# Audio tower on eight cores: the constant shift as a feature row, first products from PSUM, and another order of loads

### Which function is being tuned?

```python
h = _L0_tok_ref(x, ...)        # sign(x) convolved with sign(kernel), 3 taps, 250 -> 248 tokens, 64 channels, batch norm
h = h + attn(layernorm(h))     # 8 heads of 8
h = h + ffn(layernorm(h))      # gelu(x @ W1), softmax gate over 8 experts, the best expert's product

# attn: q, k, v from one projection, per head:
qgr, _ = jnp.linalg.qr(q)
kgr, _ = jnp.linalg.qr(k)
attn_grass = jnp.einsum('bhnd,bhmd->bhnm', qgr, kgr) ** 2 * grassman_scale
dots = jnp.einsum('bhnd,bhmd->bhnm', q, k)
attn_eucl = dots * scale
attn_riem = dots ** 2 * riem_scale
a = jnp.concatenate([attn_eucl, attn_riem, attn_grass], axis=1)
a = (a - bn_mean[:, None, None]) * inv + bn_beta[:, None, None]
a = jnp.einsum('oc,bcnm->bonm', conv_w, a) + conv_b[None, :, None, None]
a = jax.nn.softmax(a, axis=-1)
```

### Which lines change?

The constant shift of a head becomes a product of features: row 64 of the second feature tile is set to 1 on the q side and the k side, its mixing factor is the shift, and its twin (row 96) counts double. The bias of the exponential is then the negated row maximum itself. The first pair's products are taken by VectorE from PSUM, in the middle of the orthogonalisation; GpSimd's clearing moves to the first block, its other prologue work behind the orthogonalisation, the low part of w1 into slot 12. The expert bias is two float32r rows in place of three bfloat16 ones. x is loaded with two consecutive tokens per row of a tile, three pairs on the sync queue ahead of all packs and one on ScalarE's queue, and the packs are cut anew.

```diff
 PACKS = {
-    "urgent": (("ident", 128), ("chan", 4 * C), ("kconv", TAPS * C)),
-    "weights": (("wqk", 4 * C), ("qk_bias", 4 * C), ("bmask", H), ("dmask", D), ("eye8", D * D)),
+    "masks": (("ident", 128), ("bmask", H), ("dmask", D), ("eye8", D * D)),
+    "urgent": (("chan", 4 * C), ("kconv", TAPS * C)),
+    "weights": (("wqk", 4 * C), ("qk_bias", 4 * C)),
...
-    "halved": (("wf", V_END), ("w1", HID), ("wall", 2 * (E + E * C))),
+    "halved": (("wf", V_END), ("wall", 2 * (E + E * C))),
...
+            def load_x(eng, p):
+                eng.dma_start(xt[:, p].rearrange("p (b t) c -> p b (t c)", b=2),
+                              x[2 * p:2 * p + 2].rearrange("b (p t) c -> p b (t c)", t=2)).then_inc(x_in[p], 16)
...
-                    for p in range(NP):
-                        sp.dma_start(xt[:, p], x[2 * p:2 * p + 2].rearrange("b (t p) c -> p (b t) c", p=XT)
-                                     ).then_inc(x_in[p], 16)
-                    for pack in ("halved", "late"):
+                    for p in (0, 1, 3):
+                        load_x(sp, p)
+                    for pack in ("weights", "halved", "late"):
                         sp.dma_start(packed[pack][:], packs[pack]).then_inc(loaded[pack], 16)
...
-                    for pack in ("urgent", "weights"):
+                    for pack in ("urgent", "masks"):
                         act.dma_start(packed[pack][:], packs[pack]).then_inc(loaded[pack], 16)
+                    load_x(act, 2)
...
-                        act.wait_ge(ebias_ready, S + 1)
+                        act.wait_ge(nmax_ready, S + 1)
...
-                                                       ACT.Exp, bias=ebias[:, sp_, o:o + 1])
+                                                       ACT.Exp, bias=nmax[:, sp_, o:o + 1])
...
-                    def bias(S, sp_, u):
-                        pool.wait_ge(nmax_ready, S + 1)
-                        sh = shift_o[:, UH * u:UH * u + UH]
-                        gp.tensor_tensor(nms[:, sp_], nmax[:, sp_], sh, ALU.subtract).then_inc(nms_ready, 1)
-                        pool.wait_ge(nms_ready, S + 1)
...
-                        gp.tensor_tensor(ebias[:, sp_], nms[:, sp_], sh, ALU.add).then_inc(ebias_ready, 1)
+                    def fill_unit(n, tile):
+                        gp.memset(tile[UNIT_ROW:UNIT_ROW + 1], 1.0).then_inc(unit_row, 1)
+                        pool.wait_ge(unit_row, n)
...
                     def feature(count, k, q, par):
...
+                        if k in (T_Q3, T_K3):
...
+                            pool.wait_ge(side_free, count + 1)
+                            fill_unit(2 * q + (1 if k == T_Q3 else 2), fq[:, par, 1, :] if k == T_Q3 else kx[:, 2, :])
...
                     def prologue():
...
-                        product(2, fq[:, 0, 0, :], q2_raw, qa[:])
-                        product(3, fq[:, 0, 1, :], q3_raw, qa[:])
...
-                        product(5, kx[:, 1], k2_raw, ka)
-                        product(6, k3_made, k3_raw, ka)
...
+                        pool.wait_ge(spread_ready, 2)
+                        pool.wait_ge(qs_high, 1)
                         gp.tensor_tensor(qs[C:], qa[C:], qs[C:].bitcast(F32), ALU.subtract).then_inc(qs_ready, 1)
...
+                        pool.wait_ge(piece_ready, 12)
+                        for n, ft in ((0, 2), (1, 0), (2, 1)):
+                            pool.wait_ge(kh_ready, n + 1)
+                            gp.tensor_tensor(fkl[:, 0, ft, :], kx[:, n], fkh[:, 0, ft, :].bitcast(F32), ALU.subtract
+                                             ).then_inc(kl_ready, 1)
...
                     def grassmann():
...
+                        def first_product(k):
...
+                            nv.scalar_tensor_tensor(out=dst, in0=ps[:, side_bank(k, 0), 0:PW], scalar=fb[:, bias:bias + 1],
+                                                    in1=src, op0=ALU.add, op1=ALU.mult).then_inc(side_free, 1)
...
                         for d in range(D - 1):
...
+                            if d == 4:
+                                first_product(T_Q2)
+                            if d == 6:
+                                first_product(T_Q3)
...
                         for d in range(D):
...
+                            if d == 1:
+                                first_product(T_K2)
+                            if d == 4:
+                                first_product(T_K3)
```

More of the change, by code:

```diff
@@ L32 @@
 OG, UH = 4, 2
+UNIT_ROW, TWIN_ROW = C, C + D // 2
 VW, SLOT = D + 1, 32
@@ L49 @@
 PART_END = PART_ROWS[-1] + 1
+Y_LOW = 64
 def audio_tower(nc, x, packs, out):
@@ L75, in hold @@
                 at += n
-        for pack in ("urgent", "weights", "late"):
+        for pack in ("masks", "late"):
             hold(pack)
@@ L95, in audio_tower @@
         wll = sb("wll", [128, 2, E + E * C], F32R)
-        y_parts = sb("y_parts", [PART_END, E + E * C], BF16)
-        ones3 = sb("ones3", [PART_END, NT], BF16)
+        y_parts = sb("y_parts", [Y_LOW + 1, E + E * C], F32R)
+        ones2 = sb("ones2", [Y_LOW + 1, NT], F32R)
+        mbl = sb("mbl", [128, 2, 6, C], F32R)
+        oc = sb("oc", [C + 1, PW])
+        vx = sb("vx", [NT, 2, 4, H, VW])
         zh = sb("zh", [128, NP, N], F32R)
@@ L131, in audio_tower @@
         with ExitStack() as st:
-            hold("halved", st)
+            for pack in ("urgent", "weights", "halved"):
+                hold(pack, st)
             aff = sb("aff", [NT, 2, C], stack=st)
+            ones3 = sb("ones3", [PART_END, NT], BF16, stack=st)
             kc = sb("kc", [CIN, TAPS * C], stack=st)
@@ L329, in subtract @@
                         link(gp.tensor_tensor(dst, a, b, ALU.subtract))
+                    for n, (tile, value) in enumerate(((mbl[C:].bitcast(F32), 0.0), (oc[C:C + 1, :], 1.0),
+                                                       (vx[:, :, :, :, D:VW], 1.0), (ones2[:].bitcast(F32), 0.0),
+                                                       (ones2[0:1].bitcast(F32), 1.0), (ones2[Y_LOW:].bitcast(F32), 1.0))):
+                        gp.memset(tile, value).then_inc(pool_filled, 1)
+                        pool.wait_ge(pool_filled, n + 1)
                     link(gp.memset(wlo[C:, :].bitcast(F32), 0.0))
@@ L359, in low_weights @@
                             subtract(wll[:], wl, wlh[:].bitcast(F32))
+                        if p == 2:
+                            pool.wait_ge(act_hi, HI_Y)
+                            at = slice(Y_LOW, Y_LOW + 1)
+                            subtract(y_parts[at], cst["y_bias"][at], y_parts[at].bitcast(F32))
                     pipeline(((0, norm), (3, low_weights)))
@@ L431, in keep_qk @@
                                          ).then_inc(qk_kept, 1)
[L433 to L440, removed]
                     def own_blocks(p):
@@ L490, in score_bank, with tile_stepped @@
             return S % SCORE_BANKS
+        def tile_stepped(s):
+            return (s // 4 + 1) * TILES + STEPS_AT[s % 4][-1]
         def tile_of(p, k):
@@ L694, in first_layer @@
                             pe.wait_ge(gelu_done, 2 * g - 1 + c)
+                        elif c == 0:
+                            pe.wait_ge(w1_low, 2)
                         for t in range(2):
@@ L731, in feature @@
                         bank = side_bank(k, q)
-                        if bank == SIDE:
-                            pe.wait_ge(side_free, count)
+                        before = [n for n, j in enumerate(PROLOGUE[:count]) if side_bank(j, 0) == bank] if q == 0 else [count - 1]
+                        if before:
+                            pe.wait_ge(side_free, before[-1] + 1)
                         if k in (T_Q1, T_Q2, T_Q3, T_K1, T_K2, T_K3):
                             at = V_Q + 128 * (k - T_Q1) if k <= T_Q3 else V_K + 128 * (k - T_K1)
-                            pe.matmul(ps[:, SIDE, 0:PW], whi[:, at:at + 128], zs[:, q], start=True, stop=False)
-                            mm = pe.matmul(ps[:, SIDE, 0:PW], wlo[:, at:at + 128], zs[:, q], start=False, stop=True)
+                            pe.matmul(ps[:, bank, 0:PW], whi[:, at:at + 128], zs[:, q], start=True, stop=False)
+                            mm = pe.matmul(ps[:, bank, 0:PW], wlo[:, at:at + 128], zs[:, q], start=False, stop=True)
                         elif k in (T_G1, T_G2, T_G3):
@@ L862, in prologue @@
                         mm.then_inc(gathered, 1)
[L863 to L869, removed]
-                        for n, k in enumerate(PROLOGUE):
-                            if k == T_V:
+                        for n, k in enumerate(PROLOGUE):
+                            if k == T_K1:
+                                pe.wait_ge(tops_ready, NP)
+                                for j in range(D):
+                                    for half in range(2):
+                                        mm = pe.matmul(ps[half * C:(half + 1) * C, TOPS_BANK, j * D:(j + 1) * D],
```

(103 more changed lines are left out.)

84 lines of the change are left out of this document (24 added, 60 removed).

### What did one profiled run look like?

One profiled execution on the slowest core, in us unless ns is written; L12 is line 12 of the kernel. 1 busy time (PEld: TensorE's weight loads), 2 busy tenths in 40 slices (PEclk: granted clock), 3 DMA queues, 4 the chain that ended last, 5 costly groups with the idle time before them and its releaser, 6 DMA issues.

```text
span 341.6 us, 6723 instructions; the slowest of 8 cores (338.5 to 341.6 us)
## 1 busy us (share of the span) xinstructions
PE 280.5 (82%) x2388; PEld 254.3 (74%) x2388; DVE 285.1 (83%) x611; ACT 211.1 (62%) x425; POOL 221.4 (65%) x350
## 2 busy tenths in 40 slices
PE   0898434477999699999889999969999999899970
PEld 0797114367998598798779779859899899699970
DVE  1687999899797978997999999799998892668882
ACT  2050450677677487698577968758779659847440
POOL 4277272369856759767687796576776764258892
PEclk9998555568899989999999999999999999999995
DMA  4643000000000000000000000000000000000002
GB/s 113 193 118 79 0 1 0 2 0 2 0 2 0 2 1 2 2 2 2 0 2 1 2 0 2 3 0 3 1 2 2 0 2 1 3 2 0 2 14 45
DMA packets 6932, 5.18 MB, mean 15 GB/s; under 512 B 4388, under 2 KB 6388, under 8 KB 6772
## 3 DMA queue, kind: packets, MB, share of 16 engines
q1 hardware_dynamic: 6612, 4.17, 4.7%
q10 hardware_dynamic: 288, 0.60, 0.7%
HBM read 3.24 MB, written 0.51 MB: 11 GB/s over the span
## 4 chain that ended last, share of the span: by engine, by line
DVE 37%; PE 20%; issue 13%; ACT 11%; POOL 8%; DVEq 0%; POOLq 0%
DVE fx L1389 9%; DVE Fh L1398 9%; PE ps L790 8%; PE ps L716 6%; POOL Fl L1165 4%; DVE nmax L1487 3%; ACT prob L995 3%; DVE Fl L1405 2%; ACT ps L949 2%; POOL nms L1180 1%; PE ps L805 1%; DVE tmp L1613 1%; DVE q L1619 1%; DVE kx L1434 1%; PE ps L713 1%
## 5 line engine op out<-in xcount | busy, mean ns | idle before, releaser
L1165 POOL TENSOR_TENSOR Fl<-fx,Fh 128x496 fp32r<-128x496 f32 x80 | 99.9, 1249 | 37.4 <-DVE Fh L1398 32.7
L790 PE MATMUL ps<-fkh,Fh 128*124 128x248 f32 x384 | 72.9, 299 | 7.9 <-ACT Fh L1082 4.5
L1389 DVE SCALAR_TENSOR_TENSOR fx<-fg,mix,ps 128x496 f32<-128x496 f32 x96 | 69.2, 721 | 9.8 <-ACT ps L949 9.4
L995 ACT ACTIVATE prob<-ps,ebias 124x248 f32<-124x248 f32 x128 | 52.8, 466 | 36.0 <-POOL ebias L1185 35.8
L949 ACT ACTIVATE ps<-fq,mix 128x496 f32<-128x496 f32 x96 | 64.3, 688 | 13.4 <-DVE fx L1389 13.1
L790 PE MATMUL ps<-fkh,Fl 128*124 128x248 f32 x384 | 66.7, 283 | 1.5 <-POOL Fl L1165 1.5
L790 PE MATMUL ps<-fkl,Fh 128*124 128x248 f32 x384 | 66.3, 282 | 0.0
L790 PEld LDWEIGHTS ps<-fkh,Fh 128*124 128x124 f32 x384 | 55.3, 191 | 10.5 <-issue 4.7
L1398 DVE CAST Fh<-fx 128x496 fp32r<-128x496 f32 x93 | 63.0, 677 | 0.0
L790 PEld LDWEIGHTS ps<-fkh,Fl 128*124 128x124 f32 x384 | 54.4, 189 | 2.3 <-POOL Fl L1165 2.1
L790 PEld LDWEIGHTS ps<-fkl,Fh 128*124 128x124 f32 x384 | 54.5, 190 | 0.0
(11 more groups left out here) (233 smaller groups left out, 512.8 us busy)
## 6 DMA issues: line engine op xcount, KB each, us to landing
halved<-in_halved SPq DMA_DIRECT2D x1, 1064.0 KB, 8.8
xt<-in_x SPq DMA_DIRECT2D x4, 250.0 KB
late<-in_late SPq DMA_DIRECT2D x1, 516.0 KB, 7.7
zs<-zh SPq DMA_DIRECT2D x8, 62.0 KB, 2.1
zs<-zl SPq DMA_DIRECT2D x8, 62.0 KB, 2.1
out_dram<-h_all SPq DMA_DIRECT2D x4, 124.0 KB
weights<-in_weights ACTq DMA_DIRECT2D x1, 296.0 KB, 7.1
urgent<-in_urgent ACTq DMA_DIRECT2D x1, 288.0 KB, 4.6
```

The lines of the kernel that those rows point to most:

```text
L790: mm = pe.matmul(dst, F_[:, u % 2, o, ft, b * N + t * NT:b * N + (t + 1) * NT], k_[:, par, ft, b * N:(b + 1) * N], start=n == 0, stop=n == ...
L995: ins = nc.scalar.activation(prob[:, sp_, o, :], ps[0:NT, score_bank(S), o * N:(o + 1) * N], ACT.Exp, bias=ebias[:, sp_, o:o + 1])
L1165: gp.tensor_tensor(Fl[:, u % 2, o, ft, :], fx[:, k % 4], Fh[:, u % 2, o, ft, :].bitcast(F32), ALU.subtract).then_inc(lo_ready[True], 1)
L1389: nv.scalar_tensor_tensor(out=fx[:, k % 4], in0=fg[:, (par + shift) % 2, ft, :], scalar=mix[:, 1, ft, head:head + 1], in1=part(n), op0=ALU ...
```

### How fast was the old version?

| | us |
|---|---|
| device time, median of 3 (lowest, highest) | 345.2 (343.94, 353.48) |
| the profiled execution: device time | 343.47 |
| the profiled execution: span of the slowest core (core 7) | 341.6 |

### What was predicted before the run?

Bounds: VectorE alone in the orthogonalisation; the VectorE, GpSimd, TensorE, ScalarE loop in the score slots. Orthogonalisation -5.5, loading -3, slots -4, epilogue unchanged: -12.5 us, from 344.5 to 332 us; range 325 to 338.5 us.

### What happened to the run time?

The edit saved 3.9% of the run time.

The kernel after takes 331.12 us (median of 4 runs, 330.05 to 342.5) against 344.57 us before, measured beside it; the ratio is 0.9606, with a 95% interval of 0.9581 to 0.9632. One disturbed execution of each kernel, the highest, is not in the ratio. The profiled execution has a span of 328.3 us against 341.6.

The account below looks back on a forecast made before the run.

Parts of the forecast that it names:

- The step on the slots: Score slots: two GpSimd operations between row maximum and exponential vanish, about 0.6 us per slot, only partly on the path; -4 us.
- The step on the orthogonalisation: Orthogonalisation: 10 us of VectorE stretching by GpSimd goes, 2.9 us (PSUM products) and about 1.5 us come back; net -5.5 us.
- The step on the loading: Loading: longer rows, a second queue and smaller packs bring second x and halved pack forward, 1.07 us less VectorE work; -3 us.
- The other side: Three pairs: one-row fills make GpSimd wait for VectorE, giving 12 us back, 344 us; within 2% 0.14, slower 0.03.

### Why the total came out, and which steps missed

The prediction said 332 us (325 to 338.5) and the kernel takes 331.1. The total held because two steps missed in opposite directions: the slots gave 5.4 us more than forecast and the loading 4.1 us less. That the total came so close is luck.

**The main cause.** Two small GpSimd operations between the row maximum and the exponential, in each of 64 slots, are gone. Taken out of the kernel before by themselves they bring it from 344.1 to 332.8 us; put back into the kernel after they bring it from 331.1 to 342.0 us. Everything else in the change is worth about 2 us. It brings the first row maximum about 4 us forward (median of the cores: from 75.75 to 71.99 us without the two operations, from 76.12 to 72.06 with them), but the stretch from the first row maximum to the last becomes longer by it, from 203.5 to 204.9 us without the two operations and from 214.7 to 216.8 with them. Which of the moves in the slots costs that is open.

**The step on the slots was mis-sized: 4 us forecast, 9.4 us in the trace.** It counted 0.6 us of latency per slot, and only a part of it, since VectorE was nearly full. The latency alone does not make the gain: with the operations kept but the exponential not waiting for them the kernel takes 339.0 us, and only the last 3 us, to 342.0, come with the wait. What the step did not see is that GpSimd takes its work in order. Behind an operation that waits for the row maximum stand its low parts; they then run where VectorE runs a cast from SBUF to SBUF or a low part of its own, and that is held until they end (a cast took 1.47 us in place of 0.46 in one slot of the third pair). With the operations kept beside the path VectorE's busy time in the third pair is 55.75 us against 52.86 for the same operations, and the pair takes 57.96 us against 55.12. With two operations of the same shapes that wait for nothing GpSimd is as busy and the kernel takes 330.8 us: it is the place of GpSimd's work, not its amount. That VectorE was nearly full was read as a limit on the gain; part of that fullness was this stretching. With the two operations taken out of the kernel before, VectorE's busy time over the four pairs falls from 192.3 to 186.2 us, 6.1 of the 9.9 us that the pairs lose: 4.1 us in its own low parts (14.3 to 10.2) and 2.9 us in its casts, while others take 0.9 us more. The other 3.8 us are idle time of VectorE. The two shares are not independent: what the wait would cost if GpSimd's order cost nothing no run shows.

The rule behind both this and the orthogonalisation is in the Trainium skill, "SBUF — State Buffer", section "Who interferes with whom": VectorE and GpSimd share a port pair as an exclusive lock, taken by whichever starts first; operations with two SBUF inputs on VectorE contend with a GpSimd operation that reads SBUF but not with one that only writes, casts can contend, in the modes that use both ports, and reductions do not contend. The traces agree: 0.46 against 1.47 us for the cast, 0.27 us for the reduction inside GpSimd products, 0.23 us for the two-input update inside GpSimd's filling of a row.

**The step on the orthogonalisation held.** The forecast was 10 us of stretched updates gone, 2.9 us of new products and 1.5 us in the mixing given back, -5.5 us net. The chain, from the copy of the Gram blocks to the end of the second masked block, is 7.4 us shorter (25.8 to 18.3 us), and the way from its end to the first row maximum 2.1 us longer: -5.3 us. Five GpSimd products put back into it cost 4.5 us of the chain and 4 to 5 us of the kernel.

**The step on the loading failed: -3 us forecast, +1.1 us in the trace.** It took the sync queue's issue, 3.59 us for one x transfer, for what makes the second x late. After the change three are issued in 1.32 us, and the second x is used at 10.95 us, not earlier than before (10.57). So the long issue was not what held the second x; what sets the pace of the x transfers no run shows. Meanwhile the weights pack, now behind x, is used at 15.71 us in place of 8.30, and holds ScalarE, which works in order. With the old loads put into the kernel after, it takes 329.7 us, and the Gram gathering starts at 29.58 us in place of 30.37. ScalarE's wait of 1.50 us for the halved pack did go, and so did VectorE's 1.07 us at the end of the stage; neither made the first block end earlier. VectorE's last product ends at 29.38 us (28.91 before), and behind it, at 29.85 us, ends a GpSimd product of 1.27 us for the expert bias that the same change moved there. So some of the 1.1 us is not the loading's.
**The other side did not come.** The price named was 12 us, if GpSimd's new fills of the row of ones, which wait for VectorE's products, held it ahead of its low parts. Without the two operations, the stretch from the first row maximum to the last takes 203.5 us with none of the new fills and 204.9 us in the kernel after, which has them (median of the cores): the fills and all other moves in the slots cost about 1.4 us together.

### What carries over to other kernels?

An engine that works in order and meets a wait moves all the work behind it, and where two engines hold each other, the place it moves to can cost more than the latency of the wait. When an engine looks full, see whether the same operation has two durations (0.41 and 1.05 us for one cast in the pairs of the kernel before): the difference is time that another engine's schedule can give back. A long DMA issue is to be checked against the landing before it is called the cause: queue more, and see if the data comes sooner.

### What did the runs show of the hardware?

Here the holding went with the form, not the size. Operations on 8 columns, with one or two SBUF inputs, took 1.2 us against GpSimd products of 1.25 us, among them a tensor_scalar of one input (1.21 us); reductions of 128 columns and a product with a PSUM input kept their 0.27 and 0.69 us. Sixty-four pairs of GpSimd operations of 0.2 us each, free of waits, cost nothing that was measured (330.8 against 331.1 us).
